# Attention and expert routing on one core: loads of x held back, bias products moved, six norm groups in place of eight

## The chip, the core and the metric

The kernel runs on one core of one Trainium2 chip. The metric is device time of one execution in microseconds, lower is better.

## What is computed

The reference works on 2 x 1024 tokens of 128 numbers. Cut to what matters:

```
xn = layernorm(x) * gamma + beta
q, k, v = split(xn @ Wqkv) in 16 heads of 8;  q = elu(q) + 1;  k = elu(k) + 1
att = (q @ (k^T v)) / (q . sum(k) + 1e-6)
x1  = layernorm(x + (x + att @ Wout))
logits = x1 @ router_w;  e = argmax(logits);  p = softmax(logits)[e]
ffn = (gelu(x1 @ w1[e] + b1[e]) @ w2[e] + b2[e]) * p
out = layernorm(x1 + ffn)
```

There are 14 experts with a hidden width of 256. Each token goes through one expert only. All is float32.

## The kernel before

The tokens are 16 tiles of 128 (NT = 16). In the attention part they are handled as four chunks of four tiles (C = 4). VectorE takes the statistics of a chunk (`stats1`), GpSimd raises the variance to the power -0.5 (`rstd_1`), VectorE applies it to chunks 0 to 2 (`apply1`) and GpSimd to chunk 3. TensorE turns a normalized chunk over (`tr_x`), ScalarE copies it out of PSUM (`xt`), and then come the projections to q (`proj_q`) and k (`proj_k`). Gamma is multiplied into the weights by ScalarE (`scale_weight`), and beta becomes bias rows: TensorE multiplies beta with the weights (`key_biases`, `query_biases`, `value_biases`), ScalarE copies the key bias into `bk_all`, and GpSimd splits it into three bfloat16 parts in the rows of `bk_k` (`key_bias`), which `proj_k` adds with one bfloat16 matmul.

Each engine runs its own list of instructions in order, written out by hand; semaphores join them. The order of the lists is all the scheduling there is. SyncE issues the loads of x (half of chunk 0, then chunks 1, 2 and 3), then Wout, then waits for all of x, Wqkv and the router weights before it issues the big loads of w1 and w2. ScalarE's queue issues the other half of chunk 0, Wqkv, gamma, beta, b1, the router weights and b2. TensorE begins with filler matmuls (`keep_busy`), turns the rows of gamma, beta and b1 into columns once they are in (`vec_in`), and goes on to the biases.

Behind the routing the tokens stand sorted by expert in 16 tiles. An indirect DMA of GpSimd (L525) gathers each tile. There are NP = 29 steps (16 tiles + 13 changes of expert). In step j TensorE computes the hidden layer (`hidden`, L1293), ScalarE applies gelu (L720), TensorE computes the output (`output`, L1301), and VectorE adds it to its tile (`add`, L1005). A tile t is finished by step t + 13 (`done_after`). Then comes the last normalization. VectorE takes the statistics of the tile (L1037, L1039). Tiles are normalized in the groups of GROUPS: when the last tile of a group is done, VectorE writes its variances plus epsilon (`ve3`, L1043). For the first POWERS groups GpSimd computes the reciprocal root (`power_of`, L397), in its own list ahead of the store that POWER_BEFORE names; for the others VectorE computes it by a shift and three Newton steps (`root`, L1012 to L1018, eleven instructions in a chain). VectorE then writes -mean * rstd (`shift_3`, L1027) after the step that SHIFT_AFTER names, and ScalarE normalizes the tiles that APPLY_AFTER names, behind the gelu of step j + 1 (`apply`, L725). GpSimd stores each tile by an indirect DMA (`store`, L544), in the order of the tiles. SyncE waits for the 16 stores.

The loops on which the prediction rests are these: `hidden(j + 1)`, `output(j)` on TensorE; `gelu(j + 1)`, `apply(t)` on ScalarE; `add(j)`, statistics, `ve3`, `shift_3` on VectorE; `power_of`, `store(t)` on GpSimd. `output(j)` waits for gelu(j) and for add(j - 2).

Of the kernel before, what the change touches and what calls it, by code (L numbers as in the profile page):

```python
# [18 lines left out]
ALU = mybir.AluOpType  # L19
# [4 lines left out]
D = 128  # L24
# [19 lines left out]
PT = NT // NPAIR  # L44
ROOT_D = D ** -0.5
EPS_PARTS = [(0, 9.98377799987793e-07), (32, 1.622538547962904e-09), (64, -3.3928415632544784e-13)]
GROUPS = [(0, 1), (1, 2), (2, 4), (4, 6), (6, 8), (8, 11), (11, 14), (14, 16)]
POWERS = 6
POWER_BEFORE = {0: 1, 1: 2, 3: 3, 4: 4, 6: 5}
SHIFT_AFTER = {15: 1, 17: 2, 20: 3, 22: 4, 25: 5}  # L50
APPLY_AFTER = {16: [1], 18: [2], 19: [3], 21: [4], 22: [5], 23: [6], 24: [7], 25: [8], 26: [9], 27: [10],
               28: [11, 12, 13, 14, 15]}
MAGIC = float(0x5F3759DF)
SHARE_ROW = ROW + 1
SPOTS_DVE = 13
# [9 lines left out]
def done_after(j):  # L65

    return j - (E - 1) if 0 <= j - (E - 1) < NT else None
# [11 lines left out]
def build(nc, x, gamma, beta, wqkv, wout, router_w, w1, b1, w2, b2, out):  # L79
    with ExitStack() as ctx:  # L80
# [242 lines left out]
        def load_x(engine, c, tiles):  # L323
            b, h = c // CB, c % CB
            src = x[b].rearrange("(p j) d -> p j d", j=JB)[:, C * h + tiles[0]:C * h + tiles[-1] + 1, :]
            engine.dma_start(x_sb[:, C * c + tiles[0]:C * c + tiles[-1] + 1, :], src).then_inc(x_in[c], 16)

        @block.sync
        def _(sp):
            load_x(sp, 0, range(0, C // 2))  # L330
            load_x(sp, 1, range(C))
            load_x(sp, 2, range(C))
            load_x(sp, 3, range(C))
            sp.dma_start(wo_sb[:], wout).then_inc(wout_in, 16)

            for c in range(NC):
                sp.wait_ge(x_in[c], X_PARTS[c] * 16)
            sp.wait_ge(wqkv_in, 16)
            sp.wait_ge(rw_in, 16)
            sp.dma_start(w1_sb[:, :, 0:F], w1.rearrange("e d f -> d e f")).then_inc(w1_in, 16)  # L340
            sp.dma_start(w2_sb[:], w2.rearrange("e (c f) d -> f e c d", f=P)).then_inc(w2_in, 16)

            sp.wait_ge(b2_split, 1)
            sp.wait_ge(b2k_zero, 1)
            for i in range(3):
                sp.dma_start(b2_k[i:i + 1, :], b2_part[:, i, :]).then_inc(b2k_in, 16)

            def store_x1(c):
                b, h = c // CB, c % CB
                sp.wait_ge(x1_ok, X1_ACT[c])  # L350
                if X1_POOL[c]:
                    sp.wait_ge(x1p_ok, X1_POOL[c])
                sp.wait_ge(weight_ok, c // CB + 1)
                dst = x1_rows.rearrange("(b p j) d -> b p j d", b=B, j=JB)[b][:, C * h:C * h + C, :]
                sp.dma_start(dst, rows[:, C * c:C * c + C, :]).then_inc(x1_out, 16)

            def load_w1(j):
                if j >= W1_FIRST:
                    sp.wait_ge(px_ok, min(j - W1_FIRST + 1, NT))
                sp.dma_start(w1_cur[:, j, :],  # L360
                             w1_sb[:, bass.ds(e[j], 1), :].rearrange("p a n -> p (a n)")).then_inc(w1_cur_in[load_of(j)], 16)

            for c in range(NC):
                store_x1(c)

            sp.wait_ge(w1_in, 16)
            sp.wait_ge(b1_ok, 1)
            sp.wait_ge(steps_ok, 1)
            e = experts(sp)
            for j in range(NP):  # L370
                load_w1(j)

            sp.wait_ge(out_in, 16 * NT)

        @block.gpsimd
        def _(pool):
# [36 lines left out]
                pool.tensor_tensor(std[:, o], ve[:, o], rstd[:, o], ALU.mult).then_inc(std_ok, 1)  # L413

            def key_bias():
                pool.wait_ge(bk_all_ok, 1)
                pool.tensor_copy(bk_k[:, 0:D], bk_all[:]).then_inc(bk_s, 1)
                pool.wait_ge(bk_s, 2)
                pool.tensor_tensor(bk_rest[:, 0, :], bk_all[:], bk_k[:, 0:D], ALU.subtract).then_inc(bk_s, 1)
                pool.wait_ge(bk_s, 3)  # L420
                pool.tensor_copy(bk_mid[:], bk_rest[:, 0, :]).then_inc(bk_s, 1)
                pool.wait_ge(bk_s, 4)
                pool.tensor_tensor(bk_rest[:, 1, :], bk_rest[:, 0, :], bk_mid[:], ALU.subtract).then_inc(bk_s, 1)
                pool.wait_ge(bk_s, 5)
                pool.tensor_copy(bk_k[32:64, 0:D], bk_mid[32:64, :]).then_inc(bk_ok, 1)
                pool.wait_ge(bk_ok, 1)
                pool.tensor_copy(bk_k[64:96, 0:D], bk_rest[64:96, 1, :]).then_inc(bk_ok, 1)
                pool.wait_ge(bk_ok, 2)
# [127 lines left out]
        def _(act):  # L556
# [17 lines left out]
            def scale_weight(n, out_, in_):  # L574
                if n == 0:
                    act.wait_ge(wqkv_in, 16)
                act.mul(out_, in_, vec_cols[:, E * FC:E * FC + 1]).then_inc(wg_ok, 1)

            def router_centred():
                act.wait_ge(rc_ps, 1)  # L580
                act.copy(cen_r[:, D:DL], ps_rc).then_inc(rc_ok, 1)
                act.copy(wk_r[:, D:DL], ps_rc).then_inc(rc_ok, 1)
# [4 lines left out]

            def key_bias():
                act.wait_ge(bias_ps, 1)
                act.copy(bk_all[:], ps_bk).then_inc(bk_all_ok, 1)  # L590

            def biases():
# [4 lines left out]
            def xt(c):  # L597
                act.wait_ge(xt_ps, c + 1)
                act.copy(xn_t[:, C * c:C * c + C, :], ps_t[:]).then_inc(xt_ok, 1)
# [66 lines left out]

            act.preload_act_table(ACT.Exp)
            vectors()
            scale_weight(0, wk_r[:, 0:D], wqkv_sb[:, D:2 * D])
            key_bias()  # L670
            router_centred()
            scale_weight(1, wqv_g[:, 0, :], wqkv_sb[:, 0:D])
            xt(0)
            router_weights()
            biases()
            xt(1)
# [67 lines left out]
        def _(dve):  # L744
# [285 lines left out]
            for j in range(NP):  # L1030
                if j < NT:
                    weighted(j)
                add(j)
                t = done_after(j)
                if t is not None:
                    dve.wait_ge(y_free, j + 1)
                    dve.bn_stats(st3[:, t, :], acc[:, t, 0:D]).then_inc(st3_ok, 1)  # L1037
                    dve.wait_ge(st3_ok, t + 1)
                    dve.bn_aggr(mv3[:, t, :], st3[:, t, :]).then_inc(mv3_ok, 1)  # L1039
                for g, (start, end) in enumerate(GROUPS):  # L1040
                    if t == end - 1:
                        dve.wait_ge(mv3_ok, end)
                        dve.tensor_scalar(ve3[:, start:end], mv3[:, start:end, 1], LN_EPS, None,  # L1043
                                          ALU.add).then_inc(ve3_ok, 1)
                        if g >= POWERS:
                            shift_3(g)
                if j in SHIFT_AFTER:
                    shift_3(SHIFT_AFTER[j])

        @block.tensor  # L1050
        def _(pe):
# [41 lines left out]
            def proj_q(c):  # L1093
                pe.wait_ge(xt_ok, c + 1)
                if c:
                    pe.wait_ge(q_act, 2 * c)
                else:
                    pe.wait_ge(wg_ok, 2)
                    pe.wait_ge(bk_all_ok, 1)
                mm(ps_q[:], wqv_g[:, 0, :], xn_t[:, C * c:C * c + C, :].rearrange("p i n -> p (i n)")).then_inc(q_ps, 1)  # L1100

            def proj_k(c):
                pe.wait_ge(xt_ok, c + 1)
                if c >= 2:
                    pe.wait_ge(from_x_ok, c - 1)
                    pe.wait_ge(k_act, 2 * c - 2)
                if c == 1:
                    pe.wait_ge(wot_ok, 1)
                for b in range(2):
                    if c == 0 and b == 0:  # L1110
                        pe.wait_ge(wg_ok, 1)
                        pe.wait_ge(rc_ok, 2)
                        pe.wait_ge(bk_ok, 2)
                        pe.wait_ge(pick_ok, len(EPS_PARTS))
                    mm(k_of(c)[:, 2 * b:2 * b + 2, 0:DL], pick[:], bk_k[:].unsqueeze(1).to_broadcast([P, 2, DL]),
                       True, False)
                    for i in range(2):
                        last = mm(k_of(c)[:, 2 * b + i, 0:DL], xn_t[:, C * c + 2 * b + i, :], wk_r[:], False, i == 1)
                last.then_inc(k_ps, 1)
# [97 lines left out]
            def keep_busy(bank, n):  # L1217

                for i in range(n):
                    mm(bank, ones[:], nothing[:])  # L1220
# [1 line left out]
            idle_k = ps_k[:, 2, 0:240]  # L1222
            idle_r = ps_r[:, 0:240]
            pe.wait_ge(filler_ok, 2)
            keep_busy(idle_k, 30)
            pe.wait_ge(pool_c, P_IDENT)
            pe.wait_ge(vec_in, 48)
            pe.transpose(ps_vec, vec_rows[:], ident[0:E * FC + 2, 0:E * FC + 2]).then_inc(vec_ps, 1)
            key_biases()
            query_biases()  # L1230
            router_centre()
            tr_x(0)
            value_biases()
            weights_turn()
            proj_q(0)
            tr_x(1)
            proj_k(0)
# [114 lines left out]
```

## Time and profile before

| | |
|---|---|
| median of 3 runs | 104.74 us (104.53 to 105.5) |
| the profiled execution | 104.36 us |
| its span | 102.6 us |
| TensorE busy | 77.0 us, 75% of the span |
| VectorE busy | 65.8 us, 64% |
| GpSimd busy | 63.6 us, 62% |
| ScalarE busy | 59.9 us, 58% |
| TensorE in the chain that ended last | 50% of the span |
| gathers (L525), median from issue to landing | 2.7 us |
| `store` (L544) in that chain | 5% of the span |

The span runs from the first to the last event of the profiled execution; its own time is 1.76 us longer. No engine is busy throughout, so shares alone do not name a bound: the chain of waits and the order of each engine's instructions in time do. Times in the rows are from the span's start.

### The profile page before, as it was taken

How to read it: one execution, taken by the hardware profiler on the slowest of the kernel's cores; microseconds unless marked ns; L12 is line 12 of the kernel's file. 1: busy time of each engine (PE TensorE's matmuls, PEld its weight loads, DVE VectorE, ACT ScalarE, POOL GpSimd, SP SyncE). 2: the span in 40 equal slices, each digit the busy share in tenths (PEclk: the TensorE clock that was granted, in tenths of full speed). 3: DMA queues.
4: the chain of work that ended last, by engine and by line, in shares of the span. 5: the costliest groups of instructions: out<-in, count | busy, mean ns of one | idle time of the engine just before them, and what ended most of it. 6: DMA issues, size and time to landing. Idle time of an engine off the chain costs nothing.

```text
span 102.6 us, 2197 instructions
## 1 busy us (share of the span) xinstructions
PE 77.0 (75%) x590; PEld 66.3 (65%) x590; DVE 65.8 (64%) x270; ACT 59.9 (58%) x186; POOL 63.6 (62%) x109
## 2 busy tenths in 40 slices
PE   4958999999999698172869599998799999610000
PEld 3845979898887696042559499987699989400000
DVE  4699985966759789882203546555788878878200
ACT  0526796768289999991136547754567695840300
POOL 6886999900005378907767777730376897777770
PEclk9999999999999999985589999999999999996555
DMA  2947999800000000452865635561355101011110
GB/s 65 326 132 198 372 333 284 248 10 2 0 0 10 0 0 23 183 206 67 252 171 153 185 106 155 158 178 53 109 184 180 61 26 51 26 54 51 51 51 26
DMA packets 9818, 12.16 MB, mean 118 GB/s; under 512 B 1442, under 2 KB 7502, under 8 KB 9806
## 3 DMA queue, kind: packets, MB, share of 16 engines
q1 hardware_dynamic: 8276, 9.55, 28.6%
q0 software_dynamic: 1024, 2.11, 7.8%
q10 hardware_dynamic: 506, 0.36, 1.2%
q8 instruction: 5, 0.08, 0.3%
q14 instruction: 7, 0.06, 0.2%
HBM read 6.07 MB, written 2.11 MB: 80 GB/s over the span
## 4 chain that ended last, share of the span: by engine, by line
PE 50%; ACT 12%; DVE 11%; DMA 8%; issue 6%; POOL 6%; ACTq 2%; POOLq 1%; DVEq 0%
PE ps_o L1055 15%; PE ps_q L1055 10%; PE ps_k L1055 9%; PE ps_a L1055 6%; POOL out L544 5%; DMA vec_rows<-L_ffn_b 4%; DMA acc<-x_rows,source 4%; PE ps_r L1055 4%; ACT rows L641 3%; ACT hid L720 2%; ACT rows L653 2%; DVE acc L1005 1%; PE ps_t L1065 1%; POOLq L80 1%; ACT k_parts L725 1%
## 5 line engine op out<-in xcount | busy, mean ns | idle before, releaser
L525 POOL DMA_INDIRECT acc<-x_rows,source x16 | 16.2, 1014 | 7.6 <-issue 3.7
L1055 PE MATMUL ps_o<-w_sb,hid 128*128 x116 | 18.8, 285 | 1.5 <-ACT hid L720 1.4
L1005 DVE SCALAR_TENSOR_TENSOR acc<-ps_o,share,acc 128x128 f32 x29 | 10.2, 351 | 14.2 <-PE ps_o L1055 11.6
L544 POOL DMA_INDIRECT out<-k_parts,source x16 | 15.9, 997 | 4.3 <-issue 3.7
L397 POOL TENSOR_TENSOR rstd<-ve,exponent 128x4 f32<-128x4 f32 (+3 forms) x14 | 12.5, 895 | 7.7 <-DVE ve L1043 6.5
L1055 PEld LDWEIGHTS ps_o<-w_sb,hid 128*128 128x128 f32 x116 | 15.2, 191 | 2.7 <-issue 2.5
L720 ACT ACTIVATE hid<-ps_q,shared 128x128 f32<-128x128 f32 x30 | 9.3, 363 | 5.5 <-PE ps_q L1055 5.1
L720 ACT ACTIVATE hid<-ps_k,shared 128x128 f32<-128x128 f32 x28 | 8.7, 362 | 6.3 <-PE ps_k L1055 5.2
L1055 PE MATMUL ps_q<-xs_t,shared 128*128 (+1 forms) x60 | 10.5, 299 | 0.8 <-ACT xs_t L715 0.8
L725 ACT ACTIVATE k_parts<-acc,shift,rstd 128x128 f32<-128x128 f32 x15 | 7.0, 489 | 6.4 <-DVE shift L1027 5.2
L1055 PE MATMUL ps_k<-xs_t,shared 128*128 x56 | 9.6, 294 | 0.9 <-ACT xs_t L715 0.9
L1055 PEld LDWEIGHTS ps_q<-xs_t,shared 128*128 128x128 f32 x60 | 8.2, 198 | 1.9 <-ACT xs_t L715 0.7
L462 POOL TENSOR_SCALAR ve<-var 128x4 f32<-128x4 f32 x4 | 0.9, 235 | 13.4 <-ACT rows L641 13.3
L1055 PEld LDWEIGHTS ps_k<-xs_t,shared 128*128 128x128 f32 x56 | 7.3, 190 | 1.7 <-issue 1.1
L1055 PE MATMUL ps_r<-nothing,ones 128*128 128x240 bf16 x31 | 5.1, 323 | 2.2 <-issue 2.2
L1055 PE MATMUL ps_o<-b_k,ones 128*128 x29 | 6.4, 219 | 0.0
L641 ACT ACTIVATE rows<-pre,neg2m_s 128x128 f32<-128x128 f32 x16 | 6.2, 392 | 0.2 <-DVE pre L861 0.2
L1055 PE MATMUL ps_k<-nothing,ones 128*128 128x240 bf16 x30 | 4.7, 335 | 1.3 <-POOL nothing L378 1.3
L1055 PEld LDWEIGHTS ps_r<-nothing,ones 128*128 128x128 bf16 x31 | 3.4, 115 | 3.0 <-issue 2.3
L715 ACT COPY xs_t<-ps_t 128x128 f32<-128x128 f32 x8 | 2.2, 269 | 5.3 <-PE ps_t L1286 5.3
L1037 DVE BATCH_NORM_STATS2 st<-acc 128x6 f32<-128x128 f32 x16 | 4.7, 294 | 0.6
L653 ACT ACTIVATE rows<-pre,shift,rstd 128x128 f32<-128x128 f32 x12 | 5.0, 482 | 0.0
(211 smaller groups left out, 191.9 us busy)
## 6 DMA issues: line engine op xcount, KB each, us to landing
shared<-w_sb SPq DMA_DIRECT2D x29, 129.0 KB, 2.3
w_sb<-L_ffn_w SPq DMA_DIRECT2D x1, 1792.0 KB, 7.8
x_rows<-rows SPq DMA_DIRECT2D x4, 258.0 KB, 2.1
x_sb<-L_attn_x SPq DMA_DIRECT2D x3, 256.0 KB, 4.1
acc<-x_rows,source POOLq DMA_INDIRECT x16, 2.7
out<-k_parts,source POOLq DMA_INDIRECT x16
wqkv_sb<-L_attn_Wqkv ACTq DMA_DIRECT2D x1, 192.0 KB, 4.0
x_sb<-L_attn_x ACTq DMA_DIRECT2D x1, 128.0 KB, 2.4
```

The source lines that it names most:

```text
L80: with ExitStack() as ctx:
L397: pool.tensor_tensor(out_, in_, exponent[:, 0:in_.shape[1]], ALU.pow).then_inc(done, 1)
L525: pool.indirect_dma_start(acc[:, t, :], None, x1_rows, bass.IndirectOffsetOnAxis(ap=source[:, t:t + 1], axis=0), bounds_check=last_token, ...
L544: pool.indirect_dma_start(out_rows, bass.IndirectOffsetOnAxis(ap=source[:, t:t + 1], axis=0), res[:, t, :], None, bounds_check=last_token, ...
L641: act.activation(rows[:, t, 0:D], pre[:, t, :], ACT.Square, bias=neg2m_s[:, t:t + 1], scale=ROOT_D, accum_out=var2[:, t:t + 1]).then_inc(v ...
L653: act.activation(rows[:, t, 0:D], pre[:, t, :], ACT.Identity, bias=shift2[:, t:t + 1], scale=rstd2[:, t:t + 1]).then_inc(x1_ok, 1)
L715: act.copy(xs_t[:, t, :], ps_xt[t % 2]).then_inc(px_ok, 1)
L720: act.activation(hid[:, k, c, :], ps_h[j % 2][:, c, :], ACT.Gelu, bias=w1_cur[:, j, F + c:F + c + 1]).then_inc(hid_ok, 1)
L725: act.activation(res[:, t, :], acc[:, t, 0:D], ACT.Identity, bias=shift3[:, t:t + 1], scale=rstd3[:, t:t + 1]).then_inc(y_ok, 1)
L1005: dve.scalar_tensor_tensor(out=tile, in0=ps_y[j % 2], scalar=share[:].rearrange("p t e -> p (t e)")[:, bass.ds(t_of[j] * ROW + j, 1)], in1 ...
L1037: dve.bn_stats(st3[:, t, :], acc[:, t, 0:D]).then_inc(st3_ok, 1)
L1055: return pe.matmul(o, l, r, start=start, stop=stop)
```

## The change

The loads of chunks 2 and 3 of x, and Wout behind them, are issued once chunk 0 has landed. The bfloat16 copy of the key bias moves from GpSimd to ScalarE, ahead of the copy of `bk_all`. On ScalarE the key bias comes before the scaled weights, q before k, and both before the copy of the first turned chunk; the router's centred weights come behind it. On TensorE the value bias product and the transpose of Wout come before the transposes of chunk 0, and there are 26 fillers in place of 30 at the start. The groups of the last normalization become six: tiles 4 to 7, 8 to 11 and 12 to 15 are one group each. The first five are GpSimd's, the last is VectorE's. Their shifts are written right behind the add of steps 21 and 27, ahead of the statistics of those steps; tiles 8 to 11 are applied behind step 27.

```diff
-GROUPS = [(0, 1), (1, 2), (2, 4), (4, 6), (6, 8), (8, 11), (11, 14), (14, 16)]
-POWERS = 6
-POWER_BEFORE = {0: 1, 1: 2, 3: 3, 4: 4, 6: 5}
-SHIFT_AFTER = {15: 1, 17: 2, 20: 3, 22: 4, 25: 5}
-APPLY_AFTER = {16: [1], 18: [2], 19: [3], 21: [4], 22: [5], 23: [6], 24: [7], 25: [8], 26: [9], 27: [10],
-               28: [11, 12, 13, 14, 15]}
+GROUPS = [(0, 1), (1, 2), (2, 4), (4, 8), (8, 12), (12, 16)]
+POWERS = 5
+POWER_BEFORE = {0: 1, 1: 2, 3: 3, 7: 4}
+SHIFT_AFTER = {15: 1, 17: 2}
+SHIFT_BEHIND_ADD = {21: 3, 27: 4}
+APPLY_AFTER = {16: [1], 18: [2], 19: [3], 21: [4], 22: [5], 23: [6], 24: [7],
+               27: [8, 9, 10, 11], 28: [12, 13, 14, 15]}
@@ sync
             load_x(sp, 0, range(0, C // 2))
             load_x(sp, 1, range(C))
+            sp.wait_ge(x_in[0], X_PARTS[0] * 16)
             load_x(sp, 2, range(C))
             load_x(sp, 3, range(C))
             sp.dma_start(wo_sb[:], wout).then_inc(wout_in, 16)
@@ gpsimd, key_bias
-                pool.wait_ge(bk_all_ok, 1)
-                pool.tensor_copy(bk_k[:, 0:D], bk_all[:]).then_inc(bk_s, 1)
+                pool.wait_ge(bk_all_ok, 2)
+                pool.tensor_tensor(bk_rest[:, 0, :], bk_all[:], bk_k[:, 0:D], ALU.subtract).then_inc(bk_s, 1)
...
@@ scalar, key_bias
                 act.wait_ge(bias_ps, 1)
+                act.wait_ge(bk_s, 1)
+                act.copy(bk_k[:, 0:D], ps_bk).then_inc(bk_all_ok, 1)
                 act.copy(bk_all[:], ps_bk).then_inc(bk_all_ok, 1)
@@ scalar
             vectors()
-            scale_weight(0, wk_r[:, 0:D], wqkv_sb[:, D:2 * D])
             key_bias()
+            scale_weight(0, wqv_g[:, 0, :], wqkv_sb[:, 0:D])
+            scale_weight(1, wk_r[:, 0:D], wqkv_sb[:, D:2 * D])
+            xt(0)
             router_centred()
-            scale_weight(1, wqv_g[:, 0, :], wqkv_sb[:, 0:D])
-            xt(0)
@@ vector
                 add(j)
+                if j in SHIFT_BEHIND_ADD:
+                    shift_3(SHIFT_BEHIND_ADD[j])
@@ tensor
-            keep_busy(idle_k, 30)
+            keep_busy(idle_k, 26)
...
             router_centre()
-            tr_x(0)
             value_biases()
             weights_turn()
+            tr_x(0)
             proj_q(0)
```

The waits of `proj_q(0)` and `proj_k(0)` are renumbered to match (wg_ok 1 and 2, bk_all_ok 2).

## Rows read from the trace of the kernel before

**Rows 1.** Chain of waits, whole span; columns: start us, us, what.

```profile
2.56 4.10 DMA vec_rows<-L_ffn_b
...
9.28 1.12 PE ps_q L1055 x2
...
54.78 3.99 DMA acc<-x_rows,source
...
98.70 0.97 POOL out L544
```

**Rows 2.** Timeline, 0 to 22 us; start, busy us, engine, line, operation, [idle before].

```profile
3.59 0.87 DVE L805 BATCH_NORM_STATS2 stats<-x_sb 128x6 f32<-128x128 f32 x4 [0.95 <-DMA x_sb<-L_attn_x]
...
6.49 2.59 DVE L781 TENSOR_SCALAR xn<-x_sb,mv,rstd 128x128 f32<-128x128 f32 x8
...
7.97 0.63 PE L1065 MATMUL ps_t<-ident,xn 128*128 128x128 f32 x4
...
8.29 0.41 ACT L577 ACTIVATE wqv_g<-wqkv_sb,vec_cols 128x128 f32<-128x128 f32 x1
...
8.64 0.59 ACT L599 COPY xn_t<-ps_t 128x512 f32<-128x512 f32 x1
```

**Rows 3.** The transfer of Wout: its issue (timeline), and issue to landing (page, part 6).

```profile
2.65 0.44 SPq L334 DMA_DIRECT2D wo_sb<-L_attn_Wout  x1
...
wo_sb<-L_attn_Wout SPq DMA_DIRECT2D x1, 64.0 KB, 4.2
```

**Rows 4.** Timeline of GpSimd, powers and stores, 77 us to the end.

```profile
77.57 0.72 POOL L397 TENSOR_TENSOR rstd<-ve,exponent 128x2 f32<-128x2 f32 x1 [0.84 <-DVE ve L1043]
...
80.83 0.74 POOL L397 TENSOR_TENSOR rstd<-ve,exponent 128x2 f32<-128x2 f32 x1
81.75 1.03 POOL L544 DMA_INDIRECT out<-k_parts,source  x1 [0.18 <-issue]
...
86.06 0.89 POOL L397 TENSOR_TENSOR rstd<-ve,exponent 128x3 f32<-128x3 f32 x1
87.14 1.04 POOL L544 DMA_INDIRECT out<-k_parts,source  x1 [0.19 <-issue]
...
98.70 0.97 POOL L544 DMA_INDIRECT out<-k_parts,source  x1 [0.30 <-issue]
```

**Rows 5.** Timeline of VectorE, variances, adds, shifts, the two Newton chains.

```profile
77.31 0.17 DVE L1043 TENSOR_SCALAR ve<-mv 128x2 f32<-128x2 f32 x1
...
81.66 0.17 DVE L1043 TENSOR_SCALAR ve<-mv 128x2 f32<-128x2 f32 x1
...
87.10 0.13 DVE L1027 SCALAR_TENSOR_TENSOR shift<-mv,rstd 128x3 f32<-128x3 f32 x1
...
87.32 0.35 DVE L1005 SCALAR_TENSOR_TENSOR acc<-ps_o,share,acc 128x128 f32 x1
...
91.31 0.35 DVE L1005 SCALAR_TENSOR_TENSOR acc<-ps_o,share,acc 128x128 f32 x1 [0.45 <-issue]
...
93.22 0.17 DVE L1043 TENSOR_SCALAR ve<-mv 128x2 f32<-128x2 f32 x1
...
95.59 0.16 DVE L1027 SCALAR_TENSOR_TENSOR shift<-mv,rstd 128x2 f32<-128x2 f32 x1
```

**Rows 6.** Timeline of ScalarE, the normalizations of tiles 4 and 8.

```profile
81.98 0.49 ACT L725 ACTIVATE k_parts<-acc,shift,rstd 128x128 f32<-128x128 f32 x1 [0.20 <-DVE shift L1027]
...
87.27 0.49 ACT L725 ACTIVATE k_parts<-acc,shift,rstd 128x128 f32<-128x128 f32 x1 [1.11 <-issue]
```

**Rows 7.** Timeline of TensorE, the output of step 23.

```profile
83.12 0.71 PE L1055 MATMUL ps_o<-w_sb,hid 128*128 x4
```

**Rows 8.** Windows: stretch, length, busy us (count) by engine, granted clock, DMA share, GB/s.

```profile
5.00:5.50 0.50, 0.50 (x7) 0.48 (x5) 0.50 (x4) 0.12 (x1) 0.26 (x1) 1.00 1.02 388
...
6.00:6.80 0.80, 0.01 (x1) 0.04 (x1) 0.77 (x7) 0.00 (x0) 0.43 (x2) 1.00 0.20 41
...
46.00:48.00 2.00, 0.00 (x0) 0.01 (x1) 0.81 (x3) 0.51 (x1) 1.28 (x2) 0.50 0.00 0
```

More of the change, by code:

```diff
@@ L415, in key_bias @@
             def key_bias():
-                pool.wait_ge(bk_all_ok, 1)
-                pool.tensor_copy(bk_k[:, 0:D], bk_all[:]).then_inc(bk_s, 1)
+                pool.wait_ge(bk_all_ok, 2)
+                pool.tensor_tensor(bk_rest[:, 0, :], bk_all[:], bk_k[:, 0:D], ALU.subtract).then_inc(bk_s, 1)
                 pool.wait_ge(bk_s, 2)
-                pool.tensor_tensor(bk_rest[:, 0, :], bk_all[:], bk_k[:, 0:D], ALU.subtract).then_inc(bk_s, 1)
+                pool.tensor_copy(bk_mid[:], bk_rest[:, 0, :]).then_inc(bk_s, 1)
                 pool.wait_ge(bk_s, 3)
-                pool.tensor_copy(bk_mid[:], bk_rest[:, 0, :]).then_inc(bk_s, 1)
+                pool.tensor_tensor(bk_rest[:, 1, :], bk_rest[:, 0, :], bk_mid[:], ALU.subtract).then_inc(bk_s, 1)
                 pool.wait_ge(bk_s, 4)
-                pool.tensor_tensor(bk_rest[:, 1, :], bk_rest[:, 0, :], bk_mid[:], ALU.subtract).then_inc(bk_s, 1)
-                pool.wait_ge(bk_s, 5)
                 pool.tensor_copy(bk_k[32:64, 0:D], bk_mid[32:64, :]).then_inc(bk_ok, 1)
@@ L1097, in proj_q @@
                 else:
-                    pe.wait_ge(wg_ok, 2)
-                    pe.wait_ge(bk_all_ok, 1)
+                    pe.wait_ge(wg_ok, 1)
+                    pe.wait_ge(bk_all_ok, 2)
                 mm(ps_q[:], wqv_g[:, 0, :], xn_t[:, C * c:C * c + C, :].rearrange("p i n -> p (i n)")).then_inc(q_ps, 1)
@@ L1110, in proj_k @@
                     if c == 0 and b == 0:
-                        pe.wait_ge(wg_ok, 1)
+                        pe.wait_ge(wg_ok, 2)
                         pe.wait_ge(rc_ok, 2)
```

## The prediction

> **What bounds the kernel now.** I read the chain of waits first. From 9.28 us, where the first q projection begins, TensorE's own work leads until about 29 us; before it the chain runs through the landing of the vector rows, and it ends in GpSimd's stores, the last at 98.70 [rows 1]. So two places count: when that projection can begin, and what feeds the stores.
>
> The head, by the timeline: the chain names the vector rows, but that is one of two paths that arrive almost together. The other is x: statistics at 3.59 when chunk 0 lands, its four normalized tiles ready at half of an 8-tile row (6.49 + 2.59 / 2, about 7.75), transposes at 7.97, done at 8.60. ScalarE finished the scaled q weight at 8.70 and began the copy at 8.64 [rows 2]. The two differ by 0.1 us.
>
> The tail: count the 16 stores backwards from the last. The store at 81.75 is tile 3, 87.14 is tile 6, 98.70 is tile 15. From 87.14 on there are ten stores with nothing but the issue gap between them: (98.70 - 87.14) / 9 = 1.28 us each [rows 4]. GpSimd is behind its inputs: tile 8 is normalized from 87.27 to 87.76 [rows 6] and stored two places behind 87.14, at 89.7. Tiles 14 and 15 get their shift at 95.59, are done by about 96.7 [rows 5], and their stores still wait their turn. GpSimd's list sets the end, from the power ahead of tile 3 on; VectorE's Newton chains do not.
>
> **The head, part by part.** Holding back chunks 2 and 3 frees the queues for Wqkv and the vector rows, which land at 6.66 now [rows 1]. Even if they came at 5 us, x would hold the transposes: chunk 0 itself is issued as before, and its statistics, power and application are untouched. TensorE can start them at about 7.8 in place of 7.97 and ScalarE is free for the copy. Gain: 0.15 us; ends 0 and 0.35 (the latter if chunk 0, too, lands a little earlier). The swap of the weights, the moved copies of the centred router (two, some 0.2 us each) and the key bias copy are on ScalarE in time that it spends waiting. One GpSimd cast less (0.34 us of its chain) ends the key bias before TensorE needs it, which is no bound as soon as the first projection still takes its 1.12 us [rows 1]. Four fillers fewer: nothing; an idle stretch of 0.8 us at 6.0 left the clock at 1.00 [rows 8]. Value bias and the turn of Wout now precede the transposes; both fit in the wait for x, if Wout is there. Its issue slips from 2.65 behind the landing of x (3.55) and two issues of 0.45, to 4.5. With the measured 4.2 us [rows 3] it would land at 8.7 and hold the transposes 0.9 us. But those 4.2 us were spent behind 768 KB of chunks 1 to 3 on the same queue; the queues moved 388 GB/s up to 5.5 us and were empty soon after 6.0 [rows 8]. Held back, the 576 KB start at about 4.55 and at that rate are through by 6.1, landing near 6.8, as long after the data as now. I take nothing, and keep 0.9 as a rival. The Trainium skill, page DMA: Bandwidth & Descriptors, section Latency and other measured facts, puts the fixed cost at about 2 us and says that it falls with a lighter HBM load; by that alone Wout is there at 6.5, and the sum is the same as with my value, 1 us lower than with the row's. The loads of w1 and w2 wait for x, as now, and start at about the same time.
>
> **The tail, part by part.** Steps up to 17 are as before.
>
> Step 1, the power of group 3. It now covers tiles 4 to 7, and so waits for the variances at 81.66, where before it covered 4 and 5 and ran at 80.83 [rows 4, 5]. It stands in GpSimd's list ahead of the store of tile 3, which is long ready. Variance to power is 0.26 us (77.31 to 77.57), the power for two columns 0.74, for three 0.89, so for four 1.04 [rows 4, 5]: 81.92 to 82.96. The store of tile 3 follows 0.18 later, at 83.14 against 81.75: 1.39 us lost on the engine that sets the end. VectorE saves one variance instruction, which doesn't reach step 20 because TensorE leads there.
>
> Step 2, the one power less. From the store of tile 3 to that of tile 15 there were 16.95 us with 12 stores and two powers, so (16.95 - 12 x 1.28) / 2 = 0.8 us for a power with its gaps. One goes, the other widens from three to four (0.15): 16.95 - 0.8 + 0.15 = 16.3. Last store at 99.45, which is +0.75. This holds if no store waits for its tile.
>
> Step 3, ScalarE and TensorE. The shift of group 3 stands behind add 21 and waits for the power's end at 82.96; 0.15 later (as 86.95 to 87.10) it is written, and tile 4 is normalized 0.17 behind that, at 83.28 against 81.98 [rows 4 to 6]. Behind it on ScalarE queues gelu 23, for which output 23 on TensorE waits: 83.12 becomes 84.4 [rows 7]. On VectorE the statistics of tile 8 and add 22 queue behind the same wait, with slack. From there TensorE works back to back and keeps the 1.3.
>
> Step 4, what is won. Before, ScalarE stood 1.11 us for tile 8 [rows 6], and with the first Newton chain between them add 27 came 4.0 us behind add 26 (87.32 to 91.31 [rows 5]). Both go. Add 26 at 87.32 + 1.3 and one TensorE step of 1.1 give add 27 at 89.7. The shift of group 4 (its power, ready by 89.1, runs between the stores of 6 and 7) follows at 90.0, tile 8 is normalized from 90.2 to 90.7, its store starts at 90.9. GpSimd alone would have started it at 99.45 - 7 x 1.28 = 90.5. So +0.35.
>
> Step 5, the last group. Add 28 at 90.9 (before 92.3), variance 0.9 later, shift 2.37 behind it (93.22 to 95.59 [rows 5]; two or four columns cost the same), at 94.2; tile 12 is normalized before its store's turn at 96.0. The chain that got 1.4 us shorter is hidden behind the stores, as it was.
>
> The sum: -0.15 + 0.75 + 0.35 = +0.95 us. Against the profiled execution (104.36) that is 105.3; against the median of the runs (104.74, which is 0.38 above it) 105.7. Its own ends: head -0.35 to 0, tail +0.75 (no wait for tile 8) to +1.3: 105.1 to 106.1.
>
> **Rivals.**
>
> Faster: VectorE and ScalarE, not GpSimd's pace, set the end. Then the last normalization comes 1.4 us sooner and the head adds 0.15: 103.2. It decides from where a store takes under about 1 us in all, so that the queue drains before 96.7. Against it: ten gaps of 0.30 put down to issue, and the last three stores, beside which VectorE is idle, are no quicker. 9%.
>
> Wout late: the transposes of chunk 0 wait for it to 8.9; +0.9: 106.6. For it the 4.2 of [rows 3], against it that this was measured behind 768 KB. 12%.
>
> The clock: TensorE stands 1.3 us before output 23. If its clock falls to half, 1.2 GHz, as it stood in the idle stretch 46 to 48 [rows 8], five steps of 1.1 become nearer 1.7: +3, 108.7. Against it: the idle stretch at 6.0, 0.8 us long, did nothing to it [rows 8], and on both sides of the new wait TensorE works without a pause. The Trainium skill, page TensorE: Matmul & The Clock Gate, says that idleness takes the clock down and work brings it back; this trace agrees in both directions. 5%.
>
> The gathers: the chain has one that landed after 3.99 us [rows 1], where the median of the 16 is 2.7. A shifted head reshuffles their contention with the weight loads, by up to 1.3 either way: 104.4 or 107.0. 14%. This is a place that the change doesn't touch, where its parts then don't decide.
>
> The forecast has 60%.
>
> **How the numbers follow.** The time is that of the likeliest case, 105.7. The range 104.6 to 106.9 holds the forecast, Wout, and half of the gathers' case, and leaves out the faster rival, the clock and the rest. One per cent is 1.05 us, about what a measurement of this kernel can tell from none; the forecast lies just inside it, so its 60% split into 36 within and 24 beyond. Wout and clock are slower; the gathers split 4 faster, 5 within, 5 slower. Faster 0.13, within 0.41, slower 0.46.
>
> **What would show it.** In the profile after: first q projection at 9.1 to 9.3 with the vector rows landed before 6; the transposes of chunk 0 right behind the x path, not behind Wout. GpSimd idle about 1.1 us before a four-column power near 81.9, and the next store near 83.1. ScalarE idle over 1 us before tile 4, and output 23 late by as much. The store of tile 8 waiting for ScalarE, and eight stores of 1.28 us to the end. I am wrong if the power of group 3 starts before 81.5, if stores after tile 8 show gaps for ScalarE, or if the first q projection starts before 8.9.

## The result

The changed kernel takes 105.71 us (median of 32 runs, 104.81 to 108.5) against 104.94 us before (median of 32, 104.21 to 106.64). The ratio is 1.0063, with a 95% interval of 1.0043 to 1.0084: slower by 0.66 us, clear of zero and below one per cent. Here and below, medians are of all runs, while a ratio and its interval leave out executions in a slower state, those more than 1.5% above the fastest of the same kernel. The forecast was +0.95 us, or 105.7 on the median known then. That the number itself was hit is partly luck: the medians differ by 0.77 us, 0.18 less than forecast, and the median of before rose by 0.2 us with more runs, which made up for it.

The profiled execution took 105.23 us (before 104.36), with a span of 103.5 us (before 102.6). The page of the changed kernel, its first lines (busy time, share of the span, instructions):

```profile
span 103.5 us, 2173 instructions
...
PE 76.6 (74%) x586; PEld 66.0 (64%) x586; DVE 62.5 (60%) x255; ACT 59.8 (58%) x187; POOL 63.4 (61%) x107
```

VectorE lost 3.3 us of busy time (65.8 before) and every other engine stayed or lost a little, yet the kernel is slower. The work that went was not on the path. Where the time went stands in order, not in totals. First GpSimd in the tail of the changed kernel, from the timeline (start, busy us, line, operation, idle before and what ended it), the lines that answer to [rows 4]:

```profile
79.71 0.97 POOL L544 DMA_INDIRECT out<-k_parts,source  x1 [0.30 <-issue]
81.74 1.05 POOL L399 TENSOR_TENSOR rstd<-ve,exponent 128x4 f32<-128x4 f32 x1 [1.06 <-DVE ve L1047]
82.98 1.04 POOL L544 DMA_INDIRECT out<-k_parts,source  x1 [0.20 <-issue]
...
87.85 1.05 POOL L399 TENSOR_TENSOR rstd<-ve,exponent 128x4 f32<-128x4 f32 x1
89.09 1.03 POOL L544 DMA_INDIRECT out<-k_parts,source  x1 [0.19 <-issue]
90.64 0.98 POOL L544 DMA_INDIRECT out<-k_parts,source  x1 [0.51 <-ACT k_parts L727]
...
99.59 0.97 POOL L544 DMA_INDIRECT out<-k_parts,source  x1 [0.30 <-issue]
```

Read it from the top: the store of tile 2, then 1.06 us of nothing until the variances of tile 7 are there, then the power over four columns. The store of tile 3 is at 82.98, where it was at 81.75 [rows 4]. The second idle place is ahead of the store of tile 8: 0.51 us instead of 0.30. After it, seven gaps of 1.28 us lead to 99.59.

The other engines in the same stretch, from the same timeline:

```profile
81.48 0.17 DVE L1047 TENSOR_SCALAR ve<-mv 128x4 f32<-128x4 f32 x1
...
82.82 0.16 DVE L1029 SCALAR_TENSOR_TENSOR shift<-mv,rstd 128x4 f32<-128x4 f32 x1 [0.73 <-POOL rstd L399]
...
83.02 0.49 ACT L727 ACTIVATE k_parts<-acc,shift,rstd 128x128 f32<-128x128 f32 x1 [1.38 <-DVE shift L1029]
...
84.16 0.71 PE L1059 MATMUL ps_o<-w_sb,hid 128*128 x4 [1.09 <-ACT hid L722]
...
89.42 0.35 DVE L1007 SCALAR_TENSOR_TENSOR acc<-ps_o,share,acc 128x128 f32 x1
...
89.87 1.65 ACT L727 ACTIVATE k_parts<-acc,shift,rstd 128x128 f32<-128x128 f32 x4 [0.59 <-DVE shift L1029]
...
94.02 1.65 ACT L727 ACTIVATE k_parts<-acc,shift,rstd 128x128 f32<-128x128 f32 x4 [2.50 <-DVE shift L1029]
```

One late power reaches three engines: VectorE waits 0.73 us at the shift, ScalarE 1.38 ahead of tile 4, TensorE 1.09 ahead of output 23, which starts at 84.16 where it was at 83.12 [rows 7]. The last four tiles are normalized from 94.02, 1.8 us sooner than the last two before, and it doesn't matter: their stores stand in the queue.

To compare tails from here on I use one length, from the start of the store of tile 2 to the start of the store of tile 15. It leaves out whatever happened earlier in that execution. The store of tile 2 in the kernel before stands directly ahead of the power at 80.83 in [rows 4]:

```profile
79.84 0.97 POOL L544 DMA_INDIRECT out<-k_parts,source  x1 [0.30 <-issue]
```

Before: 79.84 to 98.70, 18.86 us. After: 79.71 to 99.59, 19.88 us, so +1.02.

The head, in the chain of waits of the changed kernel (start, us, what):

```profile
0.79 2.77 DMA x_sb<-L_attn_x
...
4.42 3.05 DMA wo_sb<-L_attn_Wout
...
7.52 0.33 PE ps_o L1079
7.85 0.45 PE ps_t L1069 x4
8.32 0.59 ACT xn_t L601
...
8.96 1.12 PE ps_q L1059 x2
...
54.54 4.14 DMA acc<-x_rows,source
```

The vector rows are gone from the chain; the transfer of Wout, held back behind chunk 0, has taken their place. It lands at 7.48, TensorE turns it at once, and the transposes of chunk 0 come right behind. The first q projection starts at 8.96, 0.32 us earlier than in [rows 1]. By the gather shown last little of that is left: the transpose of the seventh tile, which waits for it, is at 58.73 against 58.81.

### The profile page after: what moved, and what is told of

It reads as the page before. It is cut to its first block, busy times and chain, and to the rows that moved or that the text cites. A ratio compares the mean times of both kernels' runs of the same rounds, so it can differ in the third digit from the quotient of the medians.

```text
span 103.5 us, 2173 instructions
## 1 busy us (share of the span) xinstructions
PE 76.6 (74%) x586; PEld 66.0 (64%) x586; DVE 62.5 (60%) x255; ACT 59.8 (58%) x187; POOL 63.4 (61%) x107
## 4 chain that ended last, share of the span: by engine, by line
PE 47%; ACT 12%; DVE 11%; DMA 10%; POOL 9%; issue 7%; POOLq 1%; SPq 1%; DVEq 1%
PE ps_o L1059 14%; PE ps_q L1059 8%; PE ps_k L1059 8%; POOL out L544 7%; PE ps_a L1059 6%; DMA acc<-x_rows,source 4%; PE ps_r L1059 4%; ACT rows L643 3%; DMA wo_sb<-L_attn_Wout 3%; ACT hid L722 3%; DMA x_sb<-L_attn_x 3%; ACT rows L655 2%; DVE acc L1007 2%; PE ps_t L1069 2%; DVE st L1041 1%
## 5 line engine op out<-in xcount | busy, mean ns | idle before, releaser
L399 POOL TENSOR_TENSOR rstd<-ve,exponent 128x4 f32<-128x4 f32 (+2 forms) x13 | 12.3, 943 | 9.5 <-DVE ve L1047 7.5
L1059 PE MATMUL ps_k<-nothing,ones 128*128 128x240 bf16 x26 | 4.2, 343 | 1.3 <-POOL nothing L380 1.3
```

Source lines behind the costliest of these rows:

```text
L399: pool.tensor_tensor(out_, in_, exponent[:, 0:in_.shape[1]], ALU.pow).then_inc(done, 1)
L1059: return pe.matmul(o, l, r, start=start, stop=stop)
```

## The experiments

Each kernel was timed in turns with the kernel before on the same chip. The twelve kernels ran on three chips, four to a chip, and the changed kernel was not timed again beside them: where a run is compared with it, one ratio to the kernel before is set against another, 1.0063. The theory: GpSimd's list sets the end, with a wait for tile 8; the rivals: the head costs the time, the new Newton chain costs it, or TensorE's stall does.

**The tail's part alone.** The constants of the groups and the shifts behind adds 21 and 27, on the kernel before.

> The kernel before with the tail's part of the change alone (six groups, shifts behind adds 21 and 27). Theory: GpSimd's list of powers and stores sets the end, so the whole loss is here: last store 1.0 us later than before (98.70 to about 99.7), a time of +0.9 to +1.1 us. Rival (the head's edit costs time by holding Wout back, and the tail is nearly neutral because VectorE's chain became shorter): +0.2 or less.

Measured: 106.01 us against 105.21, ratio 1.0075 (1.0037 to 1.0113). The tail's length in its trace is 19.79 us (81.14 to 100.93). The loss is in the tail.

**The head's part alone.**

> The kernel before with the head's part alone (late chunks, bias products first, the key bias cast on ScalarE, 26 fillers); groups as before. Theory: the first q projection starts at about 8.96 in place of 9.28, but a part of the 0.3 us is given back at the gathers, so that the last store comes 0.1 to 0.3 us sooner: -0.1 to -0.3 us. Rival (the whole head gain is carried on): -0.3 us, with the transpose at 58.8 also 0.3 earlier. Rival (Wout late): slower than before.

Measured: 105.15 against 105.21, ratio 0.9981 (0.9942 to 1.0021). Its tail is as long as before (18.81 us, 79.28 to 98.09). The gain is there by its middle value, 0.2 us, but the interval holds zero, and the ratio rests on seven of twelve runs. The two parts add up, 0.75% - 0.19% = 0.56%, to the whole change's 0.63%.

**Tiles 4 to 7 in two groups again.**

```diff
-GROUPS = [(0, 1), (1, 2), (2, 4), (4, 8), (8, 12), (12, 16)]
-POWER_BEFORE = {0: 1, 1: 2, 3: 3, 7: 4}
+GROUPS = [(0, 1), (1, 2), (2, 4), (4, 6), (6, 8), (8, 12), (12, 16)]
+POWERS = 6
+POWER_BEFORE = {0: 1, 1: 2, 3: 3, 4: 4, 7: 5}
+SHIFT_AFTER = {15: 1, 17: 2, 20: 3, 22: 4}
+SHIFT_BEHIND_ADD = {27: 5}
```

> The changed kernel with tiles 4 to 7 in two groups again, 4 and 5, 6 and 7, each with its own power and shift placed as before; tiles 8 to 15 stay in the two groups of four. Theory: GpSimd's idle 1.06 us at 80.7 goes, one power of 0.8 comes back, ScalarE and TensorE don't stand still ahead of tile 4, add 27 comes 1.0 us sooner and tile 8 is ready before its store's turn: last store at 98.7 to 98.8, 0.8 us sooner than in the changed kernel, so within 0.1 us of the kernel before. Rival (the loss lies in the late group and its Newton chain over four tiles): still +0.6 us or more over before.

Measured: 104.98 against 105.21, ratio 0.9991 (0.9957 to 1.0025). Its GpSimd timeline, the same stretch:

```profile
80.50 0.97 POOL L543 DMA_INDIRECT out<-k_parts,source  x1 [0.30 <-issue]
81.49 0.74 POOL L398 TENSOR_TENSOR rstd<-ve,exponent 128x2 f32<-128x2 f32 x1
82.42 1.04 POOL L543 DMA_INDIRECT out<-k_parts,source  x1 [0.18 <-issue]
...
89.25 1.04 POOL L543 DMA_INDIRECT out<-k_parts,source  x1 [0.19 <-issue]
90.59 0.97 POOL L543 DMA_INDIRECT out<-k_parts,source  x1 [0.30 <-ACT k_parts L726]
...
99.51 0.97 POOL L543 DMA_INDIRECT out<-k_parts,source  x1 [0.30 <-issue]
```

No gap above 0.31 us in the tail, which is 19.01 us long. The two groups of four tiles at the end, with their one Newton chain, are still in this kernel, so they are not what costs. Joining tiles 4 to 7 is. This also splits the tail's +1.02: 0.87 hang on the group of tiles 4 to 7, 0.15 remain, as much as a power over four columns takes longer than one over three (1.05 and 0.89).

**The store of tile 3 ahead of the power.**

```diff
-POWER_BEFORE = {0: 1, 1: 2, 3: 3, 7: 4}
+POWER_BEFORE = {0: 1, 1: 2, 4: 3, 7: 4}
```

> The changed kernel with the power of tiles 4 to 7 behind the store of tile 3 in GpSimd's list, not ahead of it: the store fills the idle 1.06 us. If GpSimd's pace alone sets the end: 0.3 us sooner than the changed kernel (store of tile 4 at 84.0 in place of 84.33). My theory, with the wait for tile 8 in it: the power ends 0.3 us later, and with it the shift, tile 4, gelu 23, add 27 and tile 8, whose store waits for it (90.9 in place of 90.64): 0.2 to 0.3 us slower than the changed kernel, with a longer wait for tile 8 of about 0.7 to 0.9 us.

Measured: 106.44 against 105.21, ratio 1.0122 (1.0067 to 1.0178); GpSimd:

```profile
81.60 0.97 POOL L543 DMA_INDIRECT out<-k_parts,source  x1 [0.30 <-issue]
82.59 1.05 POOL L398 TENSOR_TENSOR rstd<-ve,exponent 128x4 f32<-128x4 f32 x1
84.66 1.04 POOL L543 DMA_INDIRECT out<-k_parts,source  x1 [1.01 <-ACT k_parts L726]
...
91.43 0.97 POOL L543 DMA_INDIRECT out<-k_parts,source  x1 [0.83 <-ACT k_parts L726]
...
100.36 0.97 POOL L543 DMA_INDIRECT out<-k_parts,source  x1 [0.30 <-issue]
```

The idle time ahead of the power is filled and comes back as 1.01 us ahead of tile 4 and 0.83 ahead of tile 8, as the theory with the wait for tile 8 said. The tail is 20.03 us, 0.15 longer than in the changed kernel. By pace alone it would have been 0.3 shorter, and that falls: counted from the store of tile 2, the store of tile 4 does come 0.29 us sooner (4.33 against 4.62), but the store of tile 8 comes 0.17 later (11.10 against 10.93). The ratio's middle, from five runs, is 0.6% above the changed kernel's, more than the trace explains, but the two intervals meet.

**Tile 8 sooner.** The shift of tiles 8 to 11 behind add 26, tile 8 applied behind step 26.

> The changed kernel with the shift of tiles 8 to 11 behind add 26 in place of 27, and tile 8 applied behind step 26 (ahead of gelu 28), 9 to 11 behind step 27. Theory: the store of tile 8 then starts at GpSimd's own pace, 1.3 us behind that of tile 7, in place of 1.55 (89.09 to 90.64): 0.2 us sooner than the changed kernel, although gelu 28, add 28 and the last Newton chain come later, because those have over 1 us to spare. Rival (the last group's chain sets the end): slower by 0.5 us or more.

Measured: 105.9 against 104.93, ratio 1.0062 (1.0029 to 1.0096), no different from the changed kernel. In the trace the wait for tile 8 is gone (90.17 to 91.52), but a wait of 0.42 us, 0.12 above the normal gap, appears ahead of tile 12, whose group came later:

```profile
90.17 1.04 POOL L543 DMA_INDIRECT out<-k_parts,source  x1 [0.19 <-issue]
91.52 0.97 POOL L543 DMA_INDIRECT out<-k_parts,source  x1 [0.30 <-issue]
...
96.73 0.97 POOL L543 DMA_INDIRECT out<-k_parts,source  x1 [0.42 <-ACT k_parts L726]
...
100.56 0.97 POOL L543 DMA_INDIRECT out<-k_parts,source  x1 [0.30 <-issue]
```

Tail 19.80 us, 0.08 shorter. The last group did not have enough to spare: counted from the store of tile 2, tile 12 is normalized 0.89 us later than in the changed kernel (15.20 against 14.31) and its store's turn comes 0.2 us sooner. The last group is next in line behind the stores.

**Groups of three and four, with ready variances.**

```diff
+GROUPS = [(0, 1), (1, 2), (2, 4), (4, 7), (7, 11), (11, 14), (14, 16)]
+POWERS = 5
+POWER_BEFORE = {0: 1, 1: 2, 3: 3, 6: 4}
+SHIFT_BEHIND_ADD = {21: 3, 25: 4}
```

(applied: 4, 5, 6 behind steps 21 to 23, 7 and 8 behind 25, 9 and 10 behind 26 and 27, the rest behind 28)

> The changed kernel with groups (4 to 6), (7 to 10), (11 to 13), (14, 15): still five powers on GpSimd, but the power of group 3 needs tile 6 and not tile 7, and stands ready when the store of tile 2 ends; the power of group 4 stands ahead of the store of tile 6, its shift behind add 25. Theory: one power less than before (0.8 us) without the idle 1.06 us: last store at about 98.3, 0.3 us sooner than in the kernel before by the tail and 0.1 to 0.3 by the head: -0.4 to -0.6 us against before. Rival (ScalarE and TensorE are held by the later shift of group 3, as in the changed kernel): no better than before.

Measured: 104.08 against 104.93, ratio 0.9873 (0.9815 to 0.9931). The sign is right, the size is more than twice what I expected. The ratio rests on four of seven runs; the other three took 105.95 to 107.42. The trace is of the one at 105.95: its tail is 18.57 us long, but its first q projection takes 1.92 us in place of 1.12, with a granted clock of 0.50 from 10 to 13 us. The next run and the one with both findings say what is solid.

**The same tail on the head of before.**

> The kernel before with the groups 4 to 6, 7 to 10, 11 to 13, 14 and 15 alone, its head untouched. Theory: one power of 0.8 us less, a little idle time more: the stretch from the store of tile 2 to that of tile 15 takes 18.6 us in place of 18.86, a time of -0.2 to -0.4 us. Rival (the 1.3% of the run with the changed head came from the tail): -0.8 us or more.

Measured: 104.77 against 105.04, ratio 0.9995 (0.9961 to 1.0028). The trace has the expected length, 18.60 us (80.43 to 99.03), 0.26 shorter than before; in the time it can't be told from nothing. So the 1.3% did not come from the tail alone.

**The turn of Wout behind the transposes of chunk 0.** The two calls on TensorE swapped back, all else as changed.

> The changed kernel with the turn of Wout behind the transposes of chunk 0, as before. Four traces show the transposes of chunk 0 held by the landing of Wout, from 7.69 to 8.00. Theory: without it they start at about 7.5 to 7.6, when x is ready, and the first q projection at 8.8 to 8.9: 0.1 to 0.4 us sooner than the changed kernel in the trace, 0.1 to 0.3 in the time. Rival (x is ready no sooner): no difference.

Measured: 105.43 against 104.93, ratio 1.0041 (1.0003 to 1.0079). TensorE at the head:

```profile
7.64 0.66 PE L1069 MATMUL ps_t<-ident,xn 128*128 128x128 f32 x4 [0.38 <-DVE xn L783]
8.14 0.27 PE L1079 MATMUL ps_o<-ident,wo_sb 128*128 128x128 f32 x1
8.97 1.12 PE L1059 MATMUL ps_q<-xn_t,wqv_g 128*128 128x512 f32 x2 [0.56 <-ACT xn_t L601]
```

Now VectorE's normalized tiles end TensorE's wait, not the DMA, and the first q projection is at 8.97. In the changed kernel's own trace it was at 8.96, since Wout came early there; in three other traces with the same head Wout held it to 9.18, 9.25 and 9.27. The expectation of 8.8 to 8.9 was 0.1 too early. The middle value gained, 0.2%, fits the three, but the intervals overlap.

**No wait ahead of chunks 2 and 3.** The line `sp.wait_ge(x_in[0], ...)` taken out.

> The changed kernel without the wait of SyncE ahead of chunks 2 and 3, so that x and Wout are issued as before. Theory: the vector rows land at 6.66 again, the biases run to about 8.3, Wout is long there, and the transposes of chunk 0 start at about 8.3 because the value bias and the turn of Wout now stand ahead of them; first q projection at 9.5 to 9.6, 0.3 to 0.6 us slower than the changed kernel. Rival (Wout's lateness costs as much as the earlier vector rows bring): same as the changed kernel.

Measured: 108.21 against 104.93, ratio 1.0193 (1.0108 to 1.0278), unclear: the ratio rests on two of six runs, and the other four took 107.73 to 111.06. The head, in the trace of the fastest (106.05):

```profile
6.99 0.21 PE L1231 MATMUL ps_a<-ident,vec_rows 30*128 30x30 f32 x1 [0.69 <-DMA vec_rows<-L_ffn_b]
...
8.58 0.60 PE L1068 MATMUL ps_t<-ident,xn 128*128 128x128 f32 x4
...
9.86 0.70 PE L1058 MATMUL ps_q<-xn_t,wqv_g 128*128 128x512 f32 x1 [0.67 <-ACT xn_t L600]
```

The vector rows are late again, and now the value bias and Wout stand between them and the transposes: first q projection 0.9 us later than in the changed kernel. The new order and the held loads need each other: the order without them is worse than before (9.28). The trace shows 0.3 us more lost than I expected (9.86 against 9.5 to 9.6). How much the time lost stays open; why four runs took 1.7 to 5 us more than the traced one, no trace shows.

**Thirty fillers in the changed kernel.**

> The changed kernel with 30 fillers as before. By my prediction the four fillers cost nothing: same as the changed kernel (+0.6% over before) within 0.2%. By the traces in which the fillers run until 6.5 with 26, thirty end at 7.3 and push the biases and the transposes behind them: up to 0.5 us slower than the changed kernel.

Measured: 105.93 against 105.04, ratio 1.0075 (1.0037 to 1.0113), 0.12% above the changed kernel, inside the noise. But the fillers take a different time in each execution. Their row in four traces (start, busy us, x count), first the changed kernel's:

```profile
1.29 4.21 PE L1059 MATMUL ps_k<-nothing,ones 128*128 128x240 bf16 x26 [1.29 <-POOL nothing L380]
```

The kernel with tile 8 sooner:

```profile
1.29 5.29 PE L1058 MATMUL ps_k<-nothing,ones 128*128 128x240 bf16 x26 [1.29 <-POOL nothing L379]
```

This kernel, with thirty:

```profile
1.29 4.92 PE L1059 MATMUL ps_k<-nothing,ones 128*128 128x240 bf16 x30 [1.29 <-POOL nothing L380]
```

The groups of three and four on the head of before, also thirty:

```profile
1.29 6.17 PE L1057 MATMUL ps_k<-nothing,ones 128*128 128x240 bf16 x30 [1.29 <-POOL nothing L378]
```

The same 26 take 4.21 or 5.29 us, the same 30 take 4.92 or 6.17. In every trace with the loads held back the transpose of the vector rows follows the last filler without a wait for a DMA, at 5.43 in the changed kernel's and at 6.50 in the tile 8 one. In the long cases this reaches the first q projection: 9.40 with 26, 9.90 with 30 on the old head.

**Both findings together**, the groups of three and four and Wout behind the transposes; and the same with **20 fillers**.

> The changed kernel with both findings: tiles 4 to 6, 7 to 10, 11 to 13, 14 and 15 as groups, and the turn of Wout behind the transposes of chunk 0. Theory: the tail's 0.3 us and the head's 0.2 to 0.5 us add up: 0.5 to 1.0 us sooner than before, at least as fast as with the turn of Wout in front (0.9873 of before there).

> As the run with both findings, with 20 fillers in place of 26. Three traces show the 26 fillers running until 6.5 us and the vector rows' transpose waiting for them. If that costs time: 0.1 to 0.4 us sooner than with 26. Rival (fewer fillers leave TensorE's clock at half for longer): slower by 0.3 us or more.

Measured with 26: 104.42 against 105.04, ratio 0.9941 (0.9911 to 0.9971), from all twelve runs. With 20: ratio 0.9927 (0.9867 to 0.9986), but from two of twelve runs; the median of the twelve is 105.63, above the kernel before. So 20 fillers are not shown to be as good as 26. The trace with 20, of a run at 105.60, shows the start of the first q projection, its first matmul alone:

```profile
9.01 1.22 PE L1058 MATMUL ps_q<-xn_t,wqv_g 128*128 128x512 f32 x1 [0.57 <-ACT xn_t L600]
```

One such matmul took 0.70 in the row of 9.86 above, and the pair takes 2.07 us here against 1.13 with 26. The granted clock is 0.80 from 8.5 to 9.0 and 0.50 from 9.0 to 12.0 us; with 26 it stays at 1.00 in these windows. The third k projection then starts 1.57 us later (13.18 against 11.61). This is the rival that was named for this run. It is not proved by it, as the same fall is in the trace of the groups of three and four, with 26 fillers; the other twelve traces have 1.00 from 8.5 to 13.5 us. Seven of the twelve runs with 20 have a mean granted clock of 0.902 to 0.906, as the traced one has (0.904), and none of the twelve with 26. GpSimd with 26:

```profile
79.63 0.97 POOL L543 DMA_INDIRECT out<-k_parts,source  x1 [0.30 <-issue]
80.68 0.89 POOL L398 TENSOR_TENSOR rstd<-ve,exponent 128x3 f32<-128x3 f32 x1
81.77 1.04 POOL L543 DMA_INDIRECT out<-k_parts,source  x1 [0.20 <-issue]
...
85.44 1.04 POOL L398 TENSOR_TENSOR rstd<-ve,exponent 128x4 f32<-128x4 f32 x1
86.68 1.04 POOL L543 DMA_INDIRECT out<-k_parts,source  x1 [0.20 <-issue]
...
98.23 0.97 POOL L543 DMA_INDIRECT out<-k_parts,source  x1 [0.30 <-issue]
```

Tail 18.60 us with one power less than before and no wait in it. This kernel is faster than both: 0.6 us below before, by the two ratios, from different chips, 1.2% below the changed one. That the run with Wout in front of the transposes came out lower still (0.9873) is not explained by any row; its interval meets this one's, and I take 0.994 as the supported figure.

## Why the prediction came out as it did

The forecast of a small loss held, and so did the mechanism in the tail. In the head two of its readings missed. The forecast was 0.29 us above the measured 0.66; the tail's length accounts for 0.08 of that (+1.10 told, +1.02 found), and where the rest lies is within the noise. By its steps:

- **What bounds the end: GpSimd's list.** Shown. From the store of tile 2 on, no trace has a gap above 0.31 us in GpSimd's list, other than the 1.06 us ahead of the power of tiles 4 to 7 and the named waits for tiles 4, 8 and 12. Removing that group removed the loss, with the late Newton chain still in place.
- **Step 1, the power of group 3.** Predicted 81.92 to 82.96, store of tile 3 at 83.14; found 81.74, 1.05 us long, and the store at 82.98. The trace as a whole was 0.13 earlier there (77.44 for the power before, [rows 4] 77.57). The run with two groups shows that this is the cause.
- **Step 2, one power less.** +0.75 for pace alone; found +0.81, the tail's 1.02 without the 0.21 of step 4. The run with split groups and the two with groups of three and four fit the same arithmetic to 0.1 us.
- **Step 3, ScalarE and TensorE.** Predicted +1.3 for tile 4 and output 23; found +1.04 for both (83.02, 84.16), which is 1.17 once the 0.13 us are added by which the changed kernel came earlier to this place.
- **Step 4, the wait for tile 8.** Predicted 0.35 us; found 0.21 (0.51 for a gap of 0.30). This is the term that was somewhat too large. Removing it gained less still, since tile 12 took its place.
- **Step 5, the last group.** Hidden, as said: its shift was told for 94.2 and found at 93.82. The margin is about 1 us: its store waited 0.12 us when the chain came 0.9 us later and its turn 0.2 us sooner.
- **The head.** Predicted -0.15 with ends 0 and -0.35; the trace shows 0.32 at the first q projection, the part alone gives -0.2 us in time, interval -0.6 to +0.2. The prediction expected that projection at 9.1 to 9.3 and the transposes not behind Wout; it came at 8.96, and they stood behind Wout. **When x is ready was misread.** Half of the 8-tile row gave 7.75. In windows of 0.1 us VectorE has written the four tiles of chunk 0 by 7.60, also in the kernel before, where it writes nothing from 7.60 to 7.70. The transposes there started only at 7.97, behind the biases on TensorE. So the two paths were 0.4 us apart there and not 0.1, and the late vector rows were what held the head. That is why the gain at the projection was 0.32 and not 0.15. **Wout was mis-sized.** I costed it at nothing, landing near 6.8, with a rival at 8.7. It landed at 7.48 in the changed kernel and, by 3.2 to 3.4 us from an issue at about 4.45, at 7.7 to 7.8 in three more, and it was the DMA that ended the wait of TensorE. It cost little in the changed kernel's trace (transposes at 7.69, with x alone 7.64) and 0.3 to 0.4 us in the three. The term that was off is the rate: I let the 576 KB move at the 388 GB/s of [rows 8]. The windows of the changed kernel (stretch, length, busy by engine, granted clock, DMA share, GB/s) show less:

```profile
5.00:5.50 0.50, 0.50 (x6) 0.29 (x4) 0.50 (x4) 0.08 (x1) 0.27 (x1) 1.00 1.20 326
5.50:6.00 0.50, 0.23 (x3) 0.12 (x2) 0.47 (x4) 0.18 (x1) 0.50 (x1) 1.00 0.75 246
6.00:6.50 0.50, 0.50 (x5) 0.50 (x6) 0.47 (x6) 0.00 (x0) 0.28 (x1) 1.00 0.84 304
6.50:7.00 0.50, 0.50 (x5) 0.41 (x4) 0.50 (x3) 0.48 (x3) 0.46 (x1) 1.00 0.58 196
```

  Data moves until 7.0, at 196 to 326, and at only 106 in the half microsecond ahead of these rows. Why the full rate was not reached no run shows. The Trainium skill, page DMA: Bandwidth & Descriptors, section Latency and other measured facts, gives about 2 us of fixed cost for a transfer. The 2.9 to 3.4 us measured with the loads held back lie between that and the 4.2 of [rows 3]. Here the transfer also stands behind two chunks on its own queue; no run takes them away. The rival was half right: the waiting was real, its price 0 to 0.4 us and not 0.9.
- **The fillers.** "Nothing" is what the timing of 26 against 30 says within its noise. The reason that I gave, that the clock stays up, held in every trace with 30 and in all but one with 26; with 20 it did not hold in the one trace there is. What the prediction left out is that TensorE turns the vector rows only behind the last filler: in some executions 26 fillers last until 6.6 us.
- **The clock rival.** TensorE stood 1.09 us and the granted clock stayed at 1.00 in both windows around it, 82 to 84 and 84 to 86. It fell, as before, between 44 and 46 us behind the sparse stretch of the routing (0.78 and 0.81 in that window). The Trainium skill, page TensorE: Matmul & The Clock Gate, Part 1: The HAM clock gate, says that idleness lowers the clock; the trace agrees at the routing, and in the tail no fall is seen while TensorE still has work. The place that the prediction didn't price is the head, where two of the fourteen traces lose the clock from 9 or 10 us on, for about 3 us.
- **The gathers rival.** It did not decide the sign, but it moves single traces: the gather that TensorE waits for is the seventh in both kernels and the eighth in the head's run (59.41 there, against 60.14 before). Of the head's 0.32 us in the changed kernel's trace 0.23 were left at 53 us and 0.08 behind this gather. Whether it goes there in the average is open; no run isolates it.

## What to carry to other kernels

Ask of an engine's list that ends a kernel when it last stood idle, and count instructions from there. In this kernel each one taken out of the list was worth its length, and the one that waited for a later input cost the idle time, whatever other engines saved. Merging small operations pays only up to the size whose last input is ready when the list comes to it: groups of three and four tiles made the tail 0.26 us shorter in the trace, where four tiles, asked for too early, made it 1.02 longer. Filling the idle place with the next store did not help, since the tiles behind it then came later. When loads are held back to let small ones through, look at what else stands behind them on that queue and who turns it first.

## What the runs showed of the hardware

The same 26 matmuls of 240 columns at the start of the kernel took 4.12 to 5.29 us in different executions, with a granted clock of 1.00 in the records of all of them. The windows show when they part. All traces have 7 of these matmuls in each microsecond from 1.5 to 3.5 us. Between 4.5 and 5.0 us the changed kernel has 7 in half a microsecond and the one with tile 8 sooner has 4; the latter never comes to the faster pace before its fillers end. Why the recorded clock does not show this, no run tells. It is worth about 0.5 us at the first projection.

The clock's fall during the routing also comes at a different moment in each execution. In the run with the tail's part alone the windows read 0.95 at 42 to 44 us and 0.50 from 44 on and to 56; in the kernel before they read 1.00 up to 44, 0.81 at 44 to 46 and again 0.98 at 52 to 54. TensorE's transpose of the sixth tile is then 2.06 us later than in the kernel before (58.33 against 56.27), though the kernels do not differ up to there; the wait for the seventh gather hides most of it, and at the eighth tile 0.42 us are left. It is why a single trace can't judge an edit of a few tenths, and a length within the trace can.
